# A retrieval block in another order, with its scores as three passes of two-part operands

**Profile.** One profiled execution on the slowest core, in us unless ns is written; L12 is line 12 of the kernel. 1 busy time (PEld: TensorE's weight loads), 2 busy tenths in 40 slices (PEclk: granted clock), 3 DMA queues, 4 the chain that ended last, 5 costly groups with the idle time before them and its releaser, 6 DMA issues. The chain is left out here.

```text
span 2332.7 us, 42050 instructions
## 1 busy us (share of the span) xinstructions
PE 2080.3 (89%) x14854; PEld 1731.0 (74%) x14854; DVE 1752.0 (75%) x5180; ACT 749.6 (32%) x1431; POOL 429.0 (18%) x438
## 2 busy tenths in 40 slices
PE   5658999999999999999999996899899899889987
PEld 4447788888888889888888885666676666767675
DVE  5755887798788888888889885586685858676684
ACT  4434022112211222012211220454554545454452
POOL 4323133212331133113311331100000000000000
PEclk9877999999999999999999998999999999999999
DMA  5450000000000000000000001000000000000000
GB/s 162 165 180 12 8 7 13 13 7 7 13 13 9 8 10 13 13 7 7 13 13 7 7 10 64 18 2 27 0 27 0 27 16 11 27 0 27 0 19 10
DMA packets 51147, 57.97 MB, mean 25 GB/s; under 512 B 4001, under 2 KB 46241, under 8 KB 51105
## 3 DMA queue, kind: packets, MB, share of 16 engines
q1 hardware_dynamic: 48928, 53.23, 7.1%
q10 hardware_dynamic: 2176, 4.19, 0.5%
HBM read 40.64 MB, written 16.78 MB: 25 GB/s over the span
## 5 line engine op out<-in xcount | busy, mean ns | idle before, releaser
L740 PE MATMUL b_bank<-key_up,key_rows 128*128 128x256 f32 x2048 | 452.4, 380 | 0.0
L740 PEld LDWEIGHTS b_bank<-key_up,key_rows 128*128 128x128 f32 x2048 | 388.1, 191 | 58.0 <-issue 7.2
L731 PE MATMUL b_bank<-b_weigh_v,b_hot_u 128*128 128x64 f16 x4096 | 250.5, 252 | 53.3 <-DVE key_rows L944 51.0
L56 PE MATMUL b_bank<-b_x_hi,b_key_lo 128*128 128x256 f32 x1024 | 290.7, 284 | 0.0
L731 PEld LDWEIGHTS b_bank<-b_weigh_v,b_hot_u 128*128 128x128 f16 x4096 | 241.9, 127 | 61.0 <-DVE b_weigh_v L933 58.0
L57 PE MATMUL b_bank<-b_x_lo,b_key_hi 128*128 128x256 f32 x1024 | 285.9, 279 | 0.0
L58 PE MATMUL b_bank<-b_x_hi,b_key_hi 128*128 128x256 f32 x1024 | 285.5, 279 | 0.0
L805 ACT ACTIVATE key_rows<-b_bank 128x512 f32<-128x512 f32 x256 | 153.3, 599 | 289.6 <-PE b_bank L58 289.6
L1450 ACT ACTIVATE c_probs<-c_score,c_nmax 128x576 f32<-128x576 f32 x256 | 189.0, 740 | 175.4 <-DVE c_nmax L1562 171.1
L800 ACT ACTIVATE b_expo<-b_delta 128x64 f32<-128x64 f32 x32 | 8.2, 257 | 670.9 <-DVE b_coords L871 670.8
L1562 DVE TENSOR_REDUCE c_nmax<-c_score 128x1 f32<-128x576 f32 x256 | 188.0, 753 | 24.5 <-PE c_score L58 24.0
(11 more groups left out here) (220 smaller groups left out, 3759.6 us busy)
## 6 DMA issues: line engine op xcount, KB each, us to landing
a_xa<-in_x_dram SPq DMA_DIRECT2D x8, 512.0 KB, 3.5
a_xr<-in_x_dram SPq DMA_DIRECT2D x8, 512.0 KB, 4.8
key_rows<-in_L_ffn_key_in_dram SPq DMA_DIRECT2D x8, 512.0 KB, 4.8
key_up<-in_L_ffn_key_out_dram SPq DMA_DIRECT2D x8, 512.0 KB, 5.8
x_rows<-a_x SPq DMA_DIRECT2D x8, 512.0 KB, 3.5
x_norm_t<-a_xt ACTq DMA_DIRECT2D x8, 512.0 KB, 2.8
b_x_raw<-x_norm_t SPq DMA_DIRECT2D x16, 256.0 KB, 2.7
b_x_rows<-x_rows SPq DMA_DIRECT2D x16, 256.0 KB, 2.6
```

The lines of the kernel that those rows point to most:

```text
L56: pe.matmul(out, w_lo, x_hi, start=start, stop=False)
L731: last = pe.matmul(o, hot_u[h][:, m, :], weigh_v[h][:, m, k, :, :], start=(k == 0), stop=(k == 1))
L740: last = pe.matmul(up_b[t][:, 0:D], gated[:, v, t * P:(t + 1) * P], key_up[:, v, :], start=(v == 0), stop=(v == NV - 1))
```

**Starting point.**

- time, median of 3 runs: 2332.49 us (2332.08 to 2333.42)
- the profiled execution, its span: 2334.46 us, 2332.7 us
- TensorE matmul, VectorE, ScalarE, GpSimd busy: 89%, 75%, 32%, 18% of the span
- granted TensorE clock, mean: 0.971
- one turn, by two writes of the first tile's rows (VectorE line 950, 1042.53 and 1119.83 us): 77.3 us
- ranking one tile, keys and pairs (VectorE lines 846 to 871, from 1042.87 to 1052.49 us): 9.6 us

**Task.**

```python
q = (xn @ w_q.T).reshape(b, n, 2, h, kd).transpose(2, 0, 1, 3, 4)
sim = jnp.einsum('pbnhd,hkpd->pbnhk', q, keys)
s, i = jax.lax.top_k(sim, k)                 # k = 8, h = 8, 64 keys
sx, sy = (s[0], s[1]); ix, iy = (i[0], i[1])
all_scores = (sx[..., :, None] + sy[..., None, :]).reshape(b, n, h, k * k)
all_idx = (ix[..., :, None] * nk + iy[..., None, :]).reshape(b, n, h, k * k)
scores, pk = jax.lax.top_k(all_scores, k)
idx = jnp.take_along_axis(all_idx, pk, axis=-1)
o = jnp.einsum('bnd,bnhkd->bnhk', inputs, key_in[idx])
o = jax.nn.gelu(o, approximate=False) * jax.nn.softmax(scores, axis=-1)
return jnp.einsum('bnhk,bnhkd->bnd', o, key_out[idx])
```

**Patch.** Scores are computed from a rounded part and a remainder of each operand, in three passes with the helper `three_pass` that `down` uses; new subtractions and a copy make the parts. VectorE ranks each tile completely before it adds the finished rows of a tile, and settles the next turn's first tile at the end of a turn; GpSimd and ScalarE follow that order, and the small buffers between them are doubled. TensorE transposes the first tile's picks after 3 down groups instead of 8, the second's ahead of the scores, and computes the second tile's scores 8 slices earlier. `three_pass`:

```diff
-        score_w = sb("b_score_w", [P, C, 2 * H * K])
+        score_hi = sb("b_score_hi", [P, C, 2 * H * K], F32R)
+        score_lo = sb("b_score_lo", [P, C, 2 * H * K], F32R)
...
+        xn_hi, xn_lo = sb("b_xn_hi", [P, C, R], F32R), sb("b_xn_lo", [P, C, R], F32R)
...
-        coords = sb("b_coords", [P, 2, PICKS], U32)
+        coords = [sb(f"b_coords{t}", [P, 2, PICKS], U32) for t in range(2)]
...
-        delta = sb("b_delta", [P, H, TOP])
-        expo = sb("b_expo", [P, H, TOP])
+        delta = [sb(f"b_delta{t}", [P, H, TOP]) for t in range(2)]
+        expo = [sb(f"b_expo{t}", [P, H, TOP]) for t in range(2)]
...
-        upper = coords[:, 0, :].bitcast(F32)
+        upper = sb("b_upper", [P, PICKS])
...
+            def split_norm_low(j):
+                pool.wait_ge(xnh_ready.sem, xnh_ready.at(j, 1))
+                pool.tensor_tensor(xn_lo[:, :, :], x_norm[:, :, :], xn_hi[:, :, :].bitcast(F32), ALU.subtract) \
+                    .then_inc(xnl_ready.sem, 1)
...
             def turn(j, more):
-                place_picks(j, 1, chain)
                 if more:
+                    split_norm_low(j + 1)
                     split_low(j + 1)
-                if more:
                     place_picks(j + 1, 0, chain)
+                    place_picks(j + 1, 1, chain)
...
             def scores(j, t):
                 if t == 0:
-                    pe.wait_ge(xn_ready.sem, xn_ready.at(j, 1))
+                    pe.wait_ge(xnl_ready.sem, xnl_ready.at(j, 1))
                 pe.wait_ge(topk_read.sem, topk_read.at(j, t + 1 - 1))
                 for a in range(2):
                     for c in range(C):
-                        last = pe.matmul(sim_b[a][:, :], x_norm[:, c, t * P:(t + 1) * P],
-                                         score_w[:, c, a * H * K:(a + 1) * H * K], start=(c == 0), stop=(c == C - 1))
+                        rows, cols = slice(t * P, (t + 1) * P), slice(a * H * K, (a + 1) * H * K)
+                        last = three_pass(pe, sim_b[a][:, :], xn_hi[:, c, rows], xn_lo[:, c, rows],
+                                          score_hi[:, c, cols], score_lo[:, c, cols], c == 0, c == C - 1)
...
             def turn(i, more):
-                down(i, range(0, NV // 4))
+                down(i, range(0, 3))
                 turn_picks(i, 0)
-                down(i, range(NV // 4, NV // 2))
+                down(i, range(3, NV // 2))
                 weights(i, 0)
+                turn_picks(i, 1)
                 if more:
                     scores(i + 1, 0)
-                turn_picks(i, 1)
                 up(i, 0, range(0, 3 * NV // 4))
                 weights(i, 1)
                 up(i, 0, range(3 * NV // 4, NV))
-                up(i, 1, range(0, NV // 2))
+                up(i, 1, range(0, NV // 4))
                 if more:
                     scores(i + 1, 1)
-                up(i, 1, range(NV // 2, NV))
+                up(i, 1, range(NV // 4, NV))
...
                 last.then_inc(xn_ready.sem, 1)
+                act.wait_ge(xn_ready.sem, xn_ready.at(j, 1))
+                act.activation(xn_hi[:, :, :], x_norm[:, :, :], ACT.Copy).then_inc(xnh_ready.sem, 1)
...
                 gelus(j, range(NV // 4, NV // 2))
-                exps(j, 1)
                 if more:
                     split_high(j + 1)
-                if more:
                     exps(j + 1, 0)
+                    exps(j + 1, 1)
...
+            for a in range(2):
+                for c in range(C):
+                    dve.wait_ge(s_act.sem, 2 + 2 * a + c + 1)
+                    cols = slice(a * H * K, (a + 1) * H * K)
+                    dve.tensor_tensor(score_lo[:, c, cols], bank[2 + 2 * a + c][:, :], score_hi[:, c, cols].bitcast(F32), ALU.subtract) \
+                        .then_inc(s_dve.sem, 1)
...
             def turn(i, more, chain):
-                settle(i, 0, chain)
-                rank_pairs(i, 1, chain)
                 take_picks(i, 0, chain)
                 chain.wait()
                 one_hots(i, 0, chain)
+                settle(i, 1, chain)
                 gate(i, 0)
-                settle(i, 1, chain)
                 take_picks(i, 1, chain)
                 chain.wait()
                 one_hots(i, 1, chain)
                 gate(i, 1)
+                if more:
+                    select(i + 1, 0, chain)
                 add_rows(i, 0)
                 if more:
-                    rank_keys(i + 1, 0, chain)
-                    rank_pairs(i + 1, 0, chain)
-                    rank_keys(i + 1, 1, chain)
+                    select(i + 1, 1, chain)
+                    settle(i + 1, 0, chain)
                 add_rows(i, 1)
 
+            def select(j, t, chain):
+                rank_keys(j, t, chain)
+                rank_pairs(j, t, chain)
+
             first = Chain(dve, dve_own.sem)
-            rank_keys(0, 0, first)
-            rank_pairs(0, 0, first)
-            rank_keys(0, 1, first)
+            select(0, 0, first)
+            select(0, 1, first)
+            settle(0, 0, first)
```

More of the change, by code:

```diff
@@ L557, in retrieve_experts @@
         raw_in, xn_ready = sig("b_raw_in", 16), sig("b_xn", 1, 1)
+        xnh_ready, xnl_ready = sig("b_xnh", 1), sig("b_xnl", 1)
         xh_ready, xl_ready = sig("b_xh", 1), sig("b_xl", 1, 1)
@@ L561, in retrieve_experts @@
         picks_read = sig("b_picks_read", 4, 2)
-        cat_ready, tr_done = sig("b_cat", 2), sig("b_tr", 2)
+        cat_ready, tr_done = sig("b_cat", 2, 2), sig("b_tr", 2)
         gen_ready, w_done = sig("b_gen", 4, 1), sig("b_w", 2 * GROUPS, GROUPS)
@@ L567, in retrieve_experts @@
         rows_in, kept = sig("b_rows_in", 16), sig("b_kept", 32, 32)
-        DVE_FIRST, DVE_TURN = 5, 24
+        DVE_FIRST, DVE_TURN = 12, 24
         POOL_TILE = 5
@@ L610, in _ @@
             pool.wait_ge(consts.sem, 2)
-            for s in (xn_ready, xl_ready, sims_done, topk_read, picks_read, gen_ready, w_done, h_done, gelu_done, x2_done,
+            for s in (xn_ready, xl_ready, sims_done, topk_read, picks_read, cat_ready, gen_ready, w_done, h_done, gelu_done, x2_done,
                       kept):
@@ L622, in place_picks @@
                 wait_apart(pool, topk_done.sem, topk_done.at(j, t + 1), passed.sem)
-                pool.tensor_copy(coords_f[:, :, :], coords[:, :, :]).then_inc(picks_read.sem, 1)
+                wait_apart(pool, cat_ready.sem, cat_ready.at(j, t), passed.sem)
+                pool.tensor_copy(coords_f[:, :, :], coords[t][:, :, :]).then_inc(picks_read.sem, 1)
                 pool.tensor_copy(at_f[:, :, :, :], best_at[:, :, :, :]).then_inc(picks_read.sem, 1)
@@ L644, in turn @@
             def turn(j, more):
-                chain = Chain(pool, pool_own.sem, j * (2 * POOL_TILE) + POOL_TILE)
-                place_picks(j, 1, chain)
+                chain = Chain(pool, pool_own.sem, (j + 1) * (2 * POOL_TILE))
                 if more:
+                    split_norm_low(j + 1)
                     split_low(j + 1)
-                if more:
                     place_picks(j + 1, 0, chain)
-                assert chain.n == (2 * POOL_TILE if more else POOL_TILE), chain.n
+                    place_picks(j + 1, 1, chain)
+                assert chain.n == (2 * POOL_TILE if more else 0), chain.n
+            split_norm_low(0)
             split_low(0)
-            place_picks(0, 0, Chain(pool, pool_own.sem))
+            first = Chain(pool, pool_own.sem)
+            place_picks(0, 0, first)
+            place_picks(0, 1, first)
             with pool.Fori(0, BLOCKS - 1) as i:
@@ L679, in _ @@
                         pe.wait_ge(s_act.sem, 6 + n - 3)
-                        pe.wait_ge(s_dve.sem, n - 3)
+                        pe.wait_ge(s_dve.sem, 2 * C + n - 3)
                     for k in range(4):
@@ L685, in _ @@
             pe.wait_ge(s_act.sem, 6 + n)
-            pe.wait_ge(s_dve.sem, n)
+            pe.wait_ge(s_dve.sem, 2 * C + n)
             def scores(j, t):
                 if t == 0:
-                    pe.wait_ge(xn_ready.sem, xn_ready.at(j, 1))
+                    pe.wait_ge(xnl_ready.sem, xnl_ready.at(j, 1))
                 pe.wait_ge(topk_read.sem, topk_read.at(j, t + 1 - 1))
@@ L774, in _ @@
                     act.wait_ge(s_tr.sem, 2 + 2 * a + c + 1)
-                    act.activation(score_w[:, c, a * H * K:(a + 1) * H * K], bank[2 + 2 * a + c][:, :], ACT.Copy) \
+                    act.activation(score_hi[:, c, a * H * K:(a + 1) * H * K], bank[2 + 2 * a + c][:, :], ACT.Copy) \
                         .then_inc(s_act.sem, 1)
@@ L799, in exps @@
                 act.wait_ge(topk_done.sem, topk_done.at(j, t + 1))
-                act.activation(expo[:, :, :], delta[:, :, :], ACT.Exp).then_inc(exp_done.sem, 1)
+                act.wait_ge(cat_ready.sem, cat_ready.at(j, t + 1 - 2))
+                act.activation(expo[t][:, :, :], delta[t][:, :, :], ACT.Exp).then_inc(exp_done.sem, 1)
             def gelus(j, groups):
@@ L821, in _ @@
             exps(0, 0)
+            exps(0, 1)
```

(10 more changed lines are left out.)

**Effect.** Faster: a run takes 2.7% less time than it did.

The changed kernel takes 2271.03 us (2267.68 to 2271.78), the kernel before 2332.95 us in the same comparison: a ratio of 0.9732, with a 95% interval from 0.9715 to 0.9748. That is 62 us less, where 70 were forecast; the time lies inside the range.

A forecast was written before the change was run, and what follows sets the result against it. TensorE was taken to set the pace of the retrieval block, at 77.3 us per turn of 256 rows. Terms: 2332.5 - 51 - 8 - 21 + 5 + 5 = about 2262 us, range 2240 to 2286.

The forecast's parts named there:

- The wait inside the weight products: Expert-weight products, first tile: TensorE starts the second half 2.50 us late; picks transposed some 7 us earlier would remove this.
- the 51.0 us of waiting: TensorE's waits inside the expert-weight products over the run; nearly all to go, as one-hots are ready before the down products end.
- The second tile's wait of 0.87 us: Expert-weight products, second row tile: TensorE starts their second half 0.87 us late, part of the 51.0 us expected nearly all gone.
- The slow second half of the weights: First tile's expert-weight products: second half takes 5.36 against 3.75 us and may shorten; 8 us over 16 turns, an estimate.
- Three passes save 21 us on the scores: Scores on TensorE: twelve two-part passes need about 2.85 us instead of 3.52; 0.67 us saved, 32 times, 21 us.
- The exponentials cost 5 us over the turns: Ranking and exponentials now precede the next turn's first gelus, which TensorE needs after two down groups: 0.3 us a turn, 5 us.
- The first turn costs 5 us more: First turn: nothing hides the ranking, which with the extra subtractions of the setup costs about 5 us more.

The follow-up runs named there:

- the order alone: The changed kernel's new order of work with the scores as before, single full-precision passes and no parts made: 2271.32 us, ratio 0.9738.
- the scores alone: The kernel before, in its old order, with only the scores changed to three passes of two-part operands: 2356.31 us, ratio 1.0097.

**Why the prediction was right in the whole and wrong in its parts.**

The main cause, stated outright: the kernel became faster because VectorE gets the transposed picks of a row tile earlier, so that its one-hots and its gating no longer come after TensorE wants them. The new order of work does it; the three-pass scores add nothing as the kernel stands. With the order alone the kernel took 2271.32 us, with the whole change 2271.03, before 2332.95.

- *The wait inside the weight products goes because the first tile's transposes stand behind three down groups instead of eight.* Right. With that line alone in the old kernel it took 2292.86 us, 40 of the 62 us; with the line alone put back in the changed kernel it took 2342.66 us, slower than before. The rest of the order pays only together with that line: with late transposes, settling the second tile ahead of the first gate, 2.5 us of VectorE's time, makes the wait 3.5 to 3.6 us, where the old order had 2.5.
- *Nearly all of the 51.0 us of waiting goes.* Mis-sized: 40.4 us went and 10.6 stayed, 0.73 us a turn. The prediction saw one-hots ready in time, and did not see that VectorE would idle over 4 us (4.37 in the turn read) behind its jump back to the start of the loop. With its turns written out the wait vanished and the kernel took 2259.17 us.
- *The second tile's wait of 0.87 us goes too.* Right, but the prediction gave no reason. It is the second tile's transposes ahead of the next scores: with these put behind the scores again, its weights took 8.16 us instead of 7.12 in every regular turn, and the kernel 2288.8 us.
- *The slow second half of the weights gives back 8 us.* Right, though the 8 us had no working. It is TensorE's clock, which fell behind the 2.50 us wait in some turns (0.63 granted in the trace, mostly 1.2 GHz, then 1.00 again, 2.4 GHz) and never behind waits of 0.7 to 0.9 us. Five regular turns with a drop of 1.6 us each are the 8 us. The weights of both tiles over all 16 turns, start to start, fell by 57.7 us, from 298.7 to 241.0, of which the waits for gating are 40.4; the other 17 us are mostly these five drops, two more in the first turn (3.4 us) and a wait of 3.2 us for settled picks in the last turn. The Trainium skill, "TensorE: Matmul & The Clock Gate", section "What's actually happening", says that the array's clock is gated to 1.2 GHz by default and released to 2.4 GHz by activity; the granted clock of the trace agrees.
- *Three passes save 21 us on the scores, 0.67 us for each tile.* This is the step that failed. The scores did become shorter, by 0.65 us for the first tile and 0.45 for the second, 16 us over 15 turns. But against the order alone the first tile's weights took 0.89 us more and the down products 0.37 us more, and a regular turn is 71.90 us with the passes and 71.93 without. The larger part is a stall: VectorE is ready for its first gate 4.0 us later than with plain scores, of which 2.6 are the idle stretch behind the jump (it takes the picks about 7.55 us into the turn instead of 4.93), and the rest are instructions that take longer beside GpSimd's. With VectorE's turns written out and the passes kept, the weights took 7.13 us again and the kernel 2259.17 us, 12 us less than with the order alone; so most of the saving is there once the stall is gone. (The order alone was not run with its turns written out, but its weights have no wait left to lose.) Why the stall is longer with the passes is not shown. VectorE's loop is the same with and without them, and only four subtractions of the setup stand ahead of it in addition, so the place of the loop in the program may do it; no run moved it. In the old order, the passes alone made the kernel slower, 2356.31 us: VectorE, which is late there already, is held up further by GpSimd, and the wait grew from 2.50 to 3.57 us with twice as many clock drops behind it.
- *The exponentials cost 5 us over the turns.* They did not: from the second turn on, the wait of the down products for a gelu is about 0.2 us or none. The 0.37 us a turn that the down products did lose, about 5 us, have another source, the copy that ScalarE makes of the normalised rows for the passes. In the turn read, the gelu behind that copy begins 14.08 us into the turn instead of 13.40 with the order alone, and the two down groups that follow take 1.57 and 1.52 us instead of 1.40 each, 0.29 of the 0.37 us. No run took the copy out by itself.
- *The first turn costs 5 us more.* Mis-sized: from the start of the retrieval block to the first weights, 81.7 us after and 69.6 before, so 12 us. TensorE stood 9.2 us waiting for gelus, since ScalarE had to take the exponentials of both tiles first, the second of them released only by the end of the second ranking, and ahead of the first scores 3.9 us for the low part of the normalised rows, where it had waited 1.9 us for VectorE before. With the order alone the wait for gelus is 10.0 us, so it belongs to the order.

That the total came out close is luck in part, since misses cancel. In the traces 10.6 us of waiting stayed, the first turn cost some 7 us more than forecast and the scores gave 16 us instead of 21; against that the weights gave 17 us besides the waits for gating, where 8 were counted, and several stages shortened by a few us that no term had.

**What to carry to other kernels.**

When the engine that sets the pace waits for another one, look for the earliest point at which the first can hand over its input, and test that one line by itself: here it was worth two thirds of the whole change. A shorter product can be worth nothing, or less, while another engine is the later one: here the passes cost 1% in the old order, gave nothing in the new one, and gave 12 us once VectorE's loop was written out. Compare the kernel with and without such a part, and look for an idle stretch that the profile lists as "issue" before you drop it. A wait of some microseconds on TensorE can cost more than its length, since the clock may fall behind it, so read the granted clock of the stretch that follows.

**What had not been expected of the hardware.**

- An engine's loop can stall at its jump. In the changed kernel VectorE idles 4.1 to 4.5 us there in every regular turn, listed as "issue", and 55 instruction packets move in 780 us of regular turns. Written out, there are 20, and the idle ends with the transposes. The Trainium skill, "Runtime: NRT & Kernel Launch", section "Instruction fetch mechanics", says that a taken branch whose target is outside the pages held forces a fetch before execution goes on; the run without the jump agrees with that. The order alone moves 54 such packets, and there they cost nothing that shows, since VectorE waits 2.35 us for the transposes anyway. The kernel before and the scores alone in the old order move none in the same stretch, although their VectorE instructions are as many (5,180 and 5,184 in the run, as with the order alone and in the changed kernel). So the packets came with the new order and not with the passes; why was not tried and stays open.
- TensorE's clock can fall behind a single wait of 2.5 us and did so in only some turns with the same wait: weights of 9.7 or 11.4 us in the same kernel.
